# Last pass of a macaron block: two experts' routing weights multiplied on GpSimd, nine on VectorE in threes

## The diff under test

GpSimd, which has nothing left to do in the last pass after its two `split_shared`, multiplies chunks 0 and 1 by the routing weights, one operation of 512 columns each, with a semaphore of its own. VectorE multiplies chunks 2 to 4 behind product 4, 5 to 7 behind product 7, and 8 to 10 behind product 10; before, it did 0 to 2 behind product 3, 3 to 5 behind 6, 6 to 8 behind 9, and 9 and 10 behind 10. TensorE waits for the new semaphore for chunks 0 and 1.

```diff
+POOL_TIMES = 2
...
+        pool_inner_ready = sem("pool_inner_ready")
...
             split_shared(3, 0)
             split_shared(3, 1)
+            pool.wait_ge(comb_all_ready, 4)
+            for c in range(POOL_TIMES):
+                pool.wait_ge(dve_read_ring, dve_reads(STEP["expert", 3, c]))
+                g.tensor_tensor(inner[:, c, :], inner[:, c, :], comb_all[:, 1, :], ALU.mult).then_inc(pool_inner_ready, 1)
...
             finish_ffn(2, 1)
-            experts(3, 0, 4)
-            times_comb(3, 0, 3)
-            experts(3, 4, 7)
-            times_comb(3, 3, 6)
-            experts(3, 7, 10)
-            times_comb(3, 6, 9)
-            expert(3, 10)
-            times_comb(3, 9, EC)
+            experts(3, 0, 5)
+            times_comb(3, POOL_TIMES, 5)
+            experts(3, 5, 8)
+            times_comb(3, 5, 8)
+            experts(3, 8, EC)
+            times_comb(3, 8, EC)
             finish_ffn(3, 0)
...
                 for c in range(lo, hi):
-                    if t == 0:
-                        pe.wait_ge(inner_ready, j * EC + c + 1)
+                    if t == 0 and j == 3 and c < POOL_TIMES:
+                        pe.wait_ge(pool_inner_ready, c + 1)
+                    elif t == 0:
+                        pe.wait_ge(inner_ready, j * EC + c + 1 - (POOL_TIMES if j == 3 else 0))
```

## The program it belongs to

```python
def _L0_ffn_ref(x, router_w, shared_gate, shared_up, shared_down, w_gate, w_up, w_down):
    B, S, H, I, E, NS, TOPK = (2, 128, 256, 176, 8, 1, 2)
    ...
    shared_out = jax.nn.sigmoid(g) * u @ shared_down.T
    ...
    comb = jnp.zeros_like(weights).at[jnp.arange(N)[:, None], top_idx].add(top_w)
    xb = flat.astype(jnp.bfloat16)
    ...
    ge = jnp.einsum('nh,eih->nei', xb, wg)
    ue = jnp.einsum('nh,eih->nei', xb, wu)
    he = jax.nn.sigmoid(ge) * ue
    de = jnp.einsum('nei,ehi->neh', he, wd)
    routed = (comb.astype(jnp.bfloat16)[:, :, None] * de).astype(jnp.float32).sum(axis=1)
    return x + shared_out.reshape(Bs, Ss, Hs) + routed.reshape(Bs, Ss, Hs)
```

## The kernel as it stood

| | before |
|---|---|
| median of 3 runs | 197.19 us (197.18 to 197.21) |
| the profiled execution's own time | 197.36 us |
| its span | 195.5 us |
| busy PE / DVE / ACT / POOL | 183.4 / 151.9 / 113.2 / 69.7 us |
| granted TensorE clock | 9 tenths or more in all slices |
| last pass, 175 to 180 us: PE / DVE / ACT / POOL busy | 5.00 / 3.61 / 2.99 / 1.42 us |
| 180 to 185 us | 4.55 / 4.65 / 2.99 / 0.00 us |
| 185 to 190 us | 5.00 / 2.83 / 0.60 / 0.00 us |

### Profiler output for the unedited kernel

How to read it: one execution, slowest core, us unless ns; L and a number is a source line. 1 busy time by engine, 2 the same in 40 slices (tenths; PEclk the granted TensorE clock), 3 DMA queues, 4 the chain that set the end, 5 groups by cost and what they waited for, 6 DMA issues and landing times.

```text
span 195.5 us, 3061 instructions
## 1 busy us (share of the span) xinstructions
PE 183.4 (94%) x1014; PEld 128.9 (66%) x1014; DVE 151.9 (78%) x367; ACT 113.2 (58%) x199; POOL 69.7 (36%) x100
## 2 busy tenths in 40 slices
PE   7689969989898999999999999999999998999994
PEld 2345538944343898898448798898987436874393
DVE  2898887988959989899347999476867996878943
ACT  3268868757597263467547262537874786667500
POOL 3778964251066310600554500455005810041000
PEclk9999999999999999999999999999999999999999
DMA  5999940000000000000000000000000000011003
GB/s 154 290 251 224 407 179 3 2 0 3 0 0 2 2 3 0 0 0 0 0 3 0 0 0 3 2 0 2 3 0 0 0 0 3 0 43 66 0 3 107
DMA packets 4351, 8.59 MB, mean 44 GB/s; under 512 B 496, under 2 KB 2672, under 8 KB 4080
## 3 DMA queue, kind: packets, MB, share of 16 engines
q1 hardware_dynamic: 3328, 6.16, 8.3%
q0 software_dynamic: 720, 2.16, 5.8%
q10 hardware_dynamic: 288, 0.08, 0.2%
HBM read 9.51 MB, written 1.05 MB: 54 GB/s over the span
## 4 chain that ended last, share of the span: by engine, by line
PE 72%; DVE 8%; issue 4%; ACT 2%; DVEq 0%
PE bank L1314 18%; PE bank L1387 11%; PE bank L1372 10%; PE bank L1444 9%; PE bank L1327 8%; PE bank L1358 5%; PE bank L1410 4%; PE bank L1398 4%; PE bank L1281 2%; DVE inner L919 2%; DVE mixed L919 2%; ACT sig_bf L623 1%; ACT hT L567 1%; DVE delta L960 1%; DVE e_inv L963 1%
## 5 line engine op out<-in xcount | busy, mean ns | idle before, releaser
L1327 PE MATMUL bank<-actT_bf,expert_gu 128*128 128x512 bf16 x176 | 42.4, 380 | 2.1 <-DVE inner L919 0.9
L623 ACT ACTIVATE sig_bf<-bank 128x512 bf16<-128x512 f32 x44 | 26.0, 597 | 16.2 <-PE bank L1327 14.2
L1327 PEld LDWEIGHTS bank<-actT_bf,expert_gu 128*128 128x128 bf16 x176 | 15.7, 97 | 24.7 <-DVE inner L919 3.9
L372 POOL TENSOR_TENSOR rstd<-var_eps,minus_half 128x2 f32<-128x2 f32 x16 | 12.0, 748 | 20.3 <-DVE var_eps L843 17.2
L1444 PE MATMUL bank<-val_hi,silu_hi 128*128 128x256 f32 x64 | 18.5, 289 | 0.1
L1444 PE MATMUL bank<-val_hi,silu_lo 128*128 128x256 f32 x64 | 18.1, 283 | 0.0
L1444 PE MATMUL bank<-val_lo,silu_hi 128*128 128x256 f32 x64 | 18.1, 283 | 0.0
L919 DVE TENSOR_TENSOR inner<-sig_bf,bank 128x512 bf16<-128x512 bf16 x22 | 14.8, 682 | 2.3 <-ACT sig_bf L623 2.3
L919 DVE TENSOR_TENSOR mixed<-sig_bf,bank 128x512 bf16<-128x512 bf16 x22 | 14.7, 681 | 1.3 <-ACT sig_bf L623 1.2
L1038 DVE TENSOR_TENSOR inner<-inner,bank 128x512 f32<-128x512 f32 x16 | 10.4, 683 | 6.8 <-ACT inner L689 6.7
L826 DVE BATCH_NORM_STATS2 stats<-X 128x6 f32<-128x256 f32 x32 | 12.0, 416 | 3.1 <-DMA X<-in_x 2.9
(11 more groups left out here) (130 smaller groups left out, 439.5 us busy)
## 6 DMA issues: line engine op xcount, KB each, us to landing
expert_gu<-in_expert_gu POOLq DMA_DIRECT2D x3, 384.0 KB, 5.3
X<-in_key SPq DMA_DIRECT2D x1, 1024.0 KB, 5.9
val_stage<-in_val SPq DMA_DIRECT2D x1, 1024.0 KB, 8.1
result<-X SPq DMA_DIRECT2D x3, 256.0 KB, 2.2
expert_down<-in_expert_down POOLq DMA_DIRECT2D x1, 704.0 KB, 8.1
X<-in_x SPq DMA_DIRECT2D x2, 256.0 KB, 3.5
X<-in_x SPq DMA_DIRECT2D x1, 512.0 KB, 9.5
kv_w<-in_rkv SPq DMA_DIRECT2D x1, 512.0 KB, 4.8
```

The costliest lines, as they stand in the source:

```text
L372: g.tensor_tensor(rstd[:, q, 0, tiles], var_eps[:, q, 0, tiles], minus_half[:, tiles], ALU.pow).then_inc(rstd_ready, 1)
L623: a(sig_bf[:, n % 2, :], ring_bank(n, 0)[:, :], ACT.Sigmoid).then_inc(act_read_ring, 1)
L1327: last = mm(ring_bank(n, side)[:, :], expert_gu[:, c, side, k, :], actT_bf[:, j % 2, k, :], start=(k == 0), stop=(k == KH - 1))
```

## Expected

The prediction took TensorE to set the last pass's pace, at 0.87 us an expert plus two stalls of about 0.75 us together. Removed 0 and added 0 gave 197.19 us unchanged, range 196.9 to 197.45 us.

## Timing with the edit

The kernel needs nearly the same time, 0.22% more.

| | before | after |
|---|---|---|
| median, 10 runs each | 197.24 us (197.10 to 197.45) | 197.70 us (197.44 to 197.99) |
| ratio, 95% interval | | 1.0022 (1.0012 to 1.0032) |
| the profiled execution's own time | 197.36 us | 197.99 us |
| its span | 195.5 us | 196.2 us |
| VectorE's first product of the last pass | 176.55 us | 176.74 us |

What follows compares the result with a forecast made beforehand.

Steps and rivals of the forecast that it cites:

- TensorE stalls twice behind a multiplication, before and after: Last pass: two VectorE routing multiplications each delay a product until TensorE stops, three experts apart in both orders.
- their sum stays at about 0.75 us: Last pass: TensorE's two stalls together cost about 0.75 us before and again after; added to the critical path 0.
- about 0.6 us late: VectorE, last pass: start of the product behind a three-expert routing multiplication, delayed about 0.6 us.
- 197.19 us: Whole kernel: the predicted time, unchanged by the change; within 0.2% was given chance 0.86.
- GpSimd's two multiplications are free: Last pass: they start at about 177.3 us and end before VectorE's first multiplication at about 180.6 us.
- the predicted end, 179.9 us: GpSimd, last pass: its two multiplications end near 179.9 us, 8 us before TensorE needs them.
- The slower rival that the prediction named: Last pass: GpSimd stretches VectorE's products or first multiplication, holding TensorE about 0.6 us more: 197.8 us; chance of slower 0.08.
- the removed multiplication of 0.69 us: VectorE at 187.27 us: ended under the shared expert's products, so its removal takes 0 from the critical path.

## Looking back

### Why the prediction was wrong

The change makes the kernel 0.46 us slower (197.70 against 197.24 us), and the cause is a dependence between neighbours on VectorE. Each multiplication by the routing weights now takes in the chunk whose product stands just in front of it, and so starts 0.82 us behind that product's start where it was 0.60 us. Twice this happens in front of a product for which TensorE waits, because that product frees the PSUM banks of TensorE's next expert: 2 times 0.22 us is 0.44 us, and the last pass grew from 16.43 to 16.88 us.

- **That TensorE stalls twice behind a multiplication, before and after: right.** Both traces show two stalls, three experts apart.
- **That their sum stays at about 0.75 us: wrong, and the step that failed.** The two stalls together cost 0.67 us before and 1.12 us after, by the starts of VectorE's products. Undisturbed, three experts take 2.59 us in both kernels (176.55 to 179.14 us before, 176.74 to 179.33 us after); the six experts across the stalls take 5.85 us before (products 3 to 9, 179.14 to 184.99 us) and 6.30 us after (products 4 to 10, 180.19 to 186.49 us). The prediction moved each multiplication one expert later and took along the start of the product behind it, "about 0.6 us late". It looked at which place the multiplication has and not at what it reads. The changed groups reach one chunk further in relation to their place: 0 to 2 behind product 3 became 2 to 4 behind product 4. With one chunk on GpSimd, the places of before, and groups that need the newest product, the kernel took 197.85 us and its last pass 16.89 us; with the places of the change, and groups that leave the newest product out, it took 197.14 us and 16.43 us (the kernel before beside both: 197.26 us and 16.43 us). So the dependence makes the difference and the place none. A multiplication that waits for the newest product also reads it, and these runs do not separate the wait from the reading.
- **The price stood in the trace of before.** There the last multiplication, of chunks 9 and 10, stood behind product 10, which it needs. Four rows of VectorE's timeline of the kernel before show both cases side by side, the third multiplication (chunks 6 to 8, behind product 9) and the last:

```profile
184.99 0.69 DVE L919 TENSOR_TENSOR inner<-sig_bf,bank 128x512 bf16<-128x512 bf16 x1 [0.17 <-ACT sig_bf L623]
185.59 0.95 DVE L934 TENSOR_TENSOR inner<-inner,comb_all 128x1536 bf16<-128x1536 bf16 x1
186.46 0.68 DVE L919 TENSOR_TENSOR inner<-sig_bf,bank 128x512 bf16<-128x512 bf16 x1
187.27 0.69 DVE L934 TENSOR_TENSOR inner<-inner,comb_all 128x1024 bf16<-128x1024 bf16 x1
```

  From 184.99 to 185.59 us it is 0.60 us, from 186.46 to 187.27 us 0.81 us. The last one ended at 187.96 us, just before TensorE's down products of the chunks began at 187.97 us without idle time, so the price did not show there. Reading the waits of the changed order against these rows gives twice 0.21 us over 197.19 us, 197.6 us.
- **That GpSimd's two multiplications are free: right.** They took 2.27 us together and ended at 179.84 us, 1.17 us before VectorE's first multiplication. That the predicted end, 179.9 us, was met is partly luck: they started 0.27 us later than assumed (177.57 against 177.3 us) and took 0.29 us less (the prediction took 1.27 and 1.29 us from operations on f32). Two operations of this kind added to the kernel before, with nothing else changed, gave 197.21 us and a ratio of 1.0000 (0.9986 to 1.0014). The slower rival that the prediction named, that GpSimd stretches VectorE's work, had nearly the right size and the wrong cause. The Trainium skill, "SBUF — State Buffer", section "SBUF: two separate sides", says that GpSimd contends with VectorE operations in a two-port mode, and with those with two inputs in SBUF when GpSimd reads SBUF too. The product has one input in PSUM, and the trace agrees: 0.69 us with GpSimd at work and without. VectorE's multiplications have both inputs in SBUF, and in the last pass none of them ran beside GpSimd's two. Earlier in the kernel before, one of two chunks did, with two other GpSimd operations under way:

```profile
58.94 3.06 POOL L448 TENSOR_TENSOR e_inv<-e_inv,sig_r 128x512 f32<-128x512 f32 x2 [1.83 <-ACT e_inv L667]
59.89 0.98 DVE L934 TENSOR_TENSOR inner<-inner,comb_all 128x1024 bf16<-128x1024 bf16 x1
```

  It took 0.98 us, against 0.69 us for the same form at 187.27 us with GpSimd idle, and all five kernels show this in their traces. So GpSimd's work can stretch a multiplication here; in the last pass it was free because it ended before the first one.
- **That the removed multiplication of 0.69 us was off the path: right.** With the places of the change, one chunk on GpSimd and a fourth VectorE multiplication at the end, the kernel was as fast as before (197.14 against 197.26 us).

The Trainium skill, "VectorE: DVE Perf Modes", section "The DRAIN you can't avoid", says of eight chained VectorE copies that a semaphore after each costs nothing extra over one after the last alone. That does not carry over to a wait on the neighbour in this kernel, where every product signals its semaphore in both orders and only what the multiplication waits for differs: a wait on the operation just in front makes a start-to-start distance of 0.78 to 0.83 us, one on an older operation 0.60 to 0.61 us, with the same kind of product in front. The measurement decides.

### What to carry to other kernels

When work on an in-order engine is moved or regrouped, list for each operation the newest result that it waits for, and how many operations stand between the two; here, behind a product of 0.69 us, none in between cost 0.22 us and one in between cost nothing. Leave the newest chunk of a group to the next one, as long as the consumer can wait for it. Before moving work off an engine, see which stall it would shorten: here the multiplication saved stood under other work, and both stalls stayed.

### What the runs showed of the hardware

The 0.22 us between neighbours was not expected. VectorE starts an operation that waits for nothing recent while the record of the one in front still runs (0.60 us behind its start, where the record is 0.69 us long), and one that waits for the product in front starts 0.10 to 0.14 us after that record has ended. In the last pass of the five kernels (before, after and the three experiments) nine multiplications wait for the product in front, and their distance is 0.78 to 0.83 us (0.78 for the one of a single chunk); nine take older chunks, and theirs is 0.60 to 0.61 us.

Whether the wait or the reading of fresh data holds the operation back stays open. There is a hint that the wait is enough: with the two GpSimd operations added to the kernel before, GpSimd waited for VectorE's first product without reading it, and it too started 0.14 us after that product's record had ended (177.01 and 177.15 us). That is another engine, so it is not proof.

Two GpSimd multiplications of 128x512 in bf16 took 2.27 us together with two input buffers, and 2.04 us with both inputs from one. A VectorE multiplication of two chunks (128x1024 bf16, both inputs in SBUF) took 0.69 us with GpSimd idle and 0.97 to 0.98 us beside two GpSimd operations on f32, while the product, with one input in PSUM, kept 0.68 to 0.69 us beside GpSimd.
